# Router logits taken from x and gated y, with the norm applied afterwards, in a fused scan and expert kernel

### What does this kernel compute?

```python
# z = layernorm(x); u = silu(conv(in_proj(ctx)) + b)
delta = softplus(dt_proj @ dt_lo + dt_bias)
def step(state, xs):                      # over the 256 tokens of a sequence
    d_t, B_t, C_t, u_t = xs
    state = state * exp(d_t[..., None] * A) + (d_t * u_t)[..., None] * B_t[:, None, :]
    return state, einsum('ben,bn->be', state, C_t)
y = (y + D * u) * silu(z)
x = x + y
xn = layernorm(x)
logits = 30 * tanh((xn @ w_gate) / 30)
probs = softmax(logits); keep the top 2 of 8
out = x + sum_e (silu(xn @ w1[e]) * (xn @ w3[e])) @ w2[e] * weight[:, e]
```

### What was edited?

The logits are linear in xn, so they are taken as (x + y) times the gate's weights with their column means taken out, and multiplied by the norm's root afterwards. x is turned within the scan stage; gated y is already by columns. ScalarE makes the normed rows. In the scan stage TensorE sums the second half's product one step later, pair 1's projections come one step earlier, and most of the softplus correction goes from GpSimd to ScalarE; VectorE's delta and du of pair 0's second half go to GpSimd. The matmuls that list the slots' weights go behind the projections of slot 0. The diff, cut to its core:

```diff
@@ pool (GpSimd) @@
-            def round_one_plus(p, et): ...
-            def delta_middle(p, et, at): ...
+            def correction(n, exp, at):
+                pool.tensor_tensor(du[:, n], exp, du[:, n], ALU.subtract).then_inc(s_spp, 1)
+                pool.wait_ge(s_spp, at)
+            def delta_of_second_half():
...
+                pool.tensor_tensor(flat, du[:, 1], sp_ln[0][:, 1], ALU.add).then_inc(s_delta[1], 1)
+                pool.wait_ge(s_delta[1], 1)
+                pool.tensor_tensor(du[:, 1], flat, u[:, 1], ALU.mult).then_inc(s_du[1], 1)
...
-                        if n2 == 3:
-                            round_one_plus(1, 0)
                         if n2 == 4:
+                            for et in range(ET):
+                                pool.wait_ge(s_less, et + 1)
+                                correction(ET + et, sp_exp[1][:, et], 4 + et)
+                        if n2 == 5:
                             last_bc_part()
                             pool.wait_ge(s_bcr, 1)
-                            round_one_plus(1, 1)
-                        if n2 == 5:
-                            delta_middle(1, 0, 5)
-                            finish_delta(1, 0, 7)
+                            for et in range(ET):
+                                max_plus_ln(et)
                         if n2 == 6:
-                            delta_middle(1, 1, 7)
-                            finish_delta(1, 1, 9)
+                            finish_delta(0)
                         if n2 == 7:
+                            finish_delta(1)
                             gate_z(0)
@@ act (ScalarE) @@
                         if n2 == 3:
                             for et in range(ET):
                                 softplus_exp(1, et)
+                            for et in range(ET):
+                                one_plus_exp(et)
+                                less_one(et)
+                        if n2 in (N2 + 5, N2 + 7):
+                            x_columns((n2 - N2 - 5) // 2)
...
+            def normed_rows_of(g):
+                act.wait_ge(s_nmr, g + 1)
+                for t in range(g * TT, (g + 1) * TT):
+                    act.activation(xn[:, t], xs[:, t], ACT.Identity, scale=rstd2[:, t:t + 1],
+                                   bias=neg_mr2[:, t:t + 1]).then_inc(s_xn, 1)
@@ pe (TensorE) @@
+                def logits(g, bank):
+                    for t in range(g * TT, (g + 1) * TT):
+                        b, half = t % TT // 2, t % 2
+                        for k in range(HK):
+                            pe.matmul(ps[:, bank, t * E:(t + 1) * E], x_t[k][:, t * P:(t + 1) * P], wgc[:, k], ...)
+                        for et in range(ET):
+                            mm = pe.matmul(ps[:, bank, t * E:(t + 1) * E], yg[:, g * ET + et, b, half * P:(half + 1) * P],
+                                           wgc[:, et], ...)
+                    mm.then_inc(s_lg, 1)
...
                         if last and par and p == PAIRS - 1:
+                            pe.wait_ge(s_crow, n2 + 1)
+                            pe.wait_ge(s_xtc, HK * TG)
+                            logits(0, 7)
+                            sum_products(n2 - 1, 1)
                             pe.wait_ge(s_state, ET * n2 + 1)
                             turn_y(0)
-                            add_skip(p, False)
...
-                            if n2 == 1:
+                            if n2 == 0:
                                 x_proj(1)
-                            elif n2 == 2:
+                            elif n2 == 1:
                                 dt_proj(1)
+                            elif n2 in (N2 + 4, N2 + 6):
+                                turn_x((n2 - N2 - 4) // 2)
                             else:
                                 broadcast_c(*following)
-                            if n2 != N2:
-                                sum_products(i, par, n2, 0)
+                            if n2:
+                                sum_products(n2 - 1, 1)
...
                             if n2 == N2:
-                                sum_products(i, par, n2, 0)
-                            sum_products(i, par, n2, 1)
+                                pe.wait_ge(s_yg, ET)
+                                add_skip(1, True)
+                            sum_products(n2, 0)
...
-            turn_xn(0)
-            logits(0)
             turn_y(1)
-            turn_xn(1)
-            logits(1)
+            logits(1, 6)
...
                 project(s, e, 2, W3_AT, s_hid, s_up)
                 if s + 1 < NS:
                     turn_rows(s + 1)
+                if s == 0:
+                    list_slot_weights()
@@ dve (VectorE) @@
-                            if n2 == 2 and et == 0:
+                            if n2 == 0 and et == 1:
+                                make_u(2)
+                                make_u(3)
+                            if n2 == 1 and et == 0:
                                 bc_left(1)
...
-                            if n2 == 0 and et == 0:
-                                finish_delta(1)
...
-                for t in range(g * TT, (g + 1) * TT):
-                    dve.tensor_scalar(xn[:, t], xs[:, t], mv2[:, t, 0:1], rstd2[:, t:t + 1], ALU.subtract,
-                                      ALU.mult).then_inc(s_xn, 1)
+                dve.wait_ge(s_lg, g + 1)
+                dve.tensor_tensor(vals[:, tiles, 0:E], ps[:, bank, ...], rstd2[:, tiles]..., ALU.mult).then_inc(s_lsc, 1)
+                dve.scalar_tensor_tensor(neg_mr2[:, tiles], mv2[:, tiles, 0], -1.0, rstd2[:, tiles], ...).then_inc(s_nmr, 1)
...
             second_norm(0)
             gate_y(PAIRS - 1)
-            second_norm(1)
             dve.wait_ge(s_rconst, 18)
             choose(0)
-            normed_column(1, 1)
+            second_norm(1)
             choose(1)
```

More of the change, by code:

```diff
@@ L126, in xattn_ffn @@
         xn = u[:].rearrange("p n (h c) -> p (n h) c", c=H)
-        xnt = delta[:].rearrange("p n b l -> p (n b l)").rearrange("p (k t) -> p k t", k=HK)
+        neg_mr2 = sb("neg_mr2", [P, NT])
+        x_t = (delta[:, 0:2].rearrange("p n b l -> p (n b l)"), du[:, 0:2].rearrange("p n t -> p (n t)"))
         trim = sb("trim", [P, P], BF16)
@@ L224, in xattn_ffn @@
         s_spp = sem("softplus_gpsimd_steps")
-        s_delta = sem("delta_ready")
-        s_du = sem("du_ready")
+        s_one = sem("one_plus_exp_ready")
+        s_less = sem("one_plus_exp_less_one")
+        s_delta = [sem(f"delta_of_half_{et}_ready") for et in range(ET)]
+        s_du = [sem(f"du_of_half_{et}_ready") for et in range(ET)]
         s_ln1 = sem("ln1_steps")
@@ L247, in xattn_ffn @@
         s_xn = sem("xn_ready")
-        s_xt = sem("xn_turned")
-        s_xnt = sem("xnt_ready")
+        s_seed = sem("function_tables_loaded")
+        s_wsum = sem("router_columns_summed")
+        s_wgc = sem("router_weights_centred")
+        s_xtt = sem("x_turned")
+        s_xtc = sem("x_columns_copied")
+        s_nmr = sem("neg_mean_root_ready")
+        s_lsc = sem("logits_scaled")
         s_rconst = sem("router_constants_built")
@@ new lines, in delta_of_second_half @@
+            def delta_of_second_half():
+                exp, largest = sp_exp[0][:, 1], sp_max[0][:, 1]
+                flat = delta[:, 1].rearrange("p b l -> p (b l)")
+                pool.wait_ge(s_exp, 2)
+                pool.tensor_scalar(du[:, 1], exp, 1.0, -1.0, ALU.add, ALU.add).then_inc(s_spp, 1)
+                pool.wait_ge(s_spp, 1)
+                correction(1, exp, 2)
+                pool.wait_ge(s_max0, 2)
+                pool.tensor_tensor(du[:, 1], largest, du[:, 1], ALU.add).then_inc(s_spp, 1)
+                pool.wait_ge(s_spp, 3)
+                pool.wait_ge(s_ln, 2)
+                pool.tensor_tensor(flat, du[:, 1], sp_ln[0][:, 1], ALU.add).then_inc(s_delta[1], 1)
+                pool.wait_ge(s_delta[1], 1)
+                pool.tensor_tensor(du[:, 1], flat, u[:, 1], ALU.mult).then_inc(s_du[1], 1)
@@ new lines, in max_plus_ln, with finish_delta @@
+            def max_plus_ln(et):
+                pool.wait_ge(s_ln, ET + et + 1)
+                pool.wait_ge(s_max1, et + 1)
+                pool.tensor_tensor(sp_max[1][:, et], sp_max[1][:, et], sp_ln[1][:, et], ALU.add).then_inc(s_spp, 1)
+            def finish_delta(et):
+                n = ET + et
+                flat = delta[:, n].rearrange("p b l -> p (b l)")
+                pool.wait_ge(s_spp, 7)
+                pool.tensor_tensor(flat, du[:, n], sp_max[1][:, et], ALU.add).then_inc(s_delta[et], 1)
+                pool.wait_ge(s_delta[et], 2)
+                pool.tensor_tensor(du[:, n], flat, u[:, n], ALU.mult).then_inc(s_du[et], 1)
@@ L635, in decays @@
                                 softplus_exp(1, et)
+                            for et in range(ET):
+                                one_plus_exp(et)
+                                less_one(et)
                         if n2 == 4:
```

(99 more changed lines are left out.)

101 lines of the change are left out of this document (49 added, 52 removed).

### What did one profiled run look like?

How to read it: one execution, slowest core, us unless ns; L and a number is a source line. 1 busy time by engine, 2 the same in 40 slices (tenths; PEclk the granted TensorE clock), 3 DMA queues, 4 the chain that set the end, 5 groups by cost and what they waited for, 6 DMA issues and landing times.

```text
span 347.9 us, 3171 instructions
## 1 busy us (share of the span) xinstructions
PE 273.1 (79%) x897; PEld 141.0 (41%) x897; DVE 198.7 (57%) x299; ACT 127.9 (37%) x208; POOL 172.3 (50%) x137
## 2 busy tenths in 40 slices
PE   7997589667576868697340599999999999999940
PEld 2432123222232322244340346666666666666630
DVE  1669999998749999995749323232323232323300
ACT  1278358996415855531200011313131313131310
POOL 8066367899995676871001403444444443433231
PEclk9989899998969999999555589999999999999995
DMA  8200896000050000005660201232323232323124
GB/s 230 73 0 0 296 379 234 0 0 0 0 181 0 2 0 0 0 1 168 231 207 0 75 0 27 36 58 33 54 38 55 37 53 41 50 40 47 16 30 136
DMA packets 18160, 24.59 MB, mean 71 GB/s; under 512 B 2152, under 2 KB 13168, under 8 KB 18128
## 3 DMA queue, kind: packets, MB, share of 16 engines
q1 hardware_dynamic: 12128, 17.03, 15.0%
q0 software_dynamic: 4416, 6.03, 10.9%
q10 hardware_dynamic: 1600, 1.33, 1.1%
HBM read 19.02 MB, written 6.42 MB: 73 GB/s over the span
## 4 chain that ended last, share of the span: by engine, by line
PE 48%; DVE 21%; issue 13%; POOL 7%; ACT 4%; DMA 4%; POOLq 1%; DVEq 0%; ACTq 0%
PE ps L903 23%; PE ps L921 10%; DVE ps L1054 6%; POOL prod L453 5%; PE ps L803 3%; PE ps L913 3%; PE ps L720 3%; DVE ctx_pad L1062 2%; DMA sum_rows<-c_rows,index 2%; PE ps L864 2%; DMA channel<-in_channel_rows 2%; PE ps L895 2%; DVE du L1028 1%; DVE w_all L1062 1%; DVE u L980 1%
## 5 line engine op out<-in xcount | busy, mean ns | idle before, releaser
L803 PE MATMUL ps<-prod,ident 128*128 128x512 f32 x128 | 68.1, 658 | 29.1 <-POOL prod L453 28.4
L903 PE MATMUL ps<-w_all,c_rows 128*128 x184 | 89.2, 609 | 1.6 <-DVE c_rows L1205 1.6
L494 POOL DMA_INDIRECT sum_rows<-c_rows,index x23 | 36.4, 1584 | 83.0 <-ACT c_rows L692 77.3
L1205 DVE COPY c_rows<-ps 128x256 f32<-128x256 f32 x23 | 9.8, 425 | 92.2 <-PE ps L895 92.2
L678 ACT ACTIVATE prod<-ps 128x512 f32<-128x512 f32 x23 | 13.7, 597 | 116.6 <-PE ps L903 116.6
L601 ACT ACTIVATE w_all<-delta,neg_a 128x510 f32<-128x510 f32 x64 | 42.5, 712 | 27.1 <-DVE tapw L1062 13.5
L803 PEld LDWEIGHTS ps<-prod,ident 128*128 128x128 f32 x128 | 23.6, 201 | 62.4 <-POOL prod L453 42.6
L453 POOL TENSOR_TENSOR prod<-w_all,c_rows 128x1024 f32<-128x1024 f32 x16 | 38.3, 2400 | 14.0 <-DVE w_all L1062 14.0
L903 PEld LDWEIGHTS ps<-w_all,c_rows 128*128 128x128 f32 x184 | 34.0, 196 | 27.5 <-issue 26.4
L921 PE MATMUL ps<-w_all,c_rows 128*128 x184 | 43.6, 380 | 0.8 <-ACT c_rows L684 0.8
L1054 DVE TENSOR_TENSOR ps<-du,ps 128x1024 f32<-128x1024 f32 x32 | 38.7, 1211 | 7.8 <-PE ps L757 7.8
(11 more groups left out here) (186 smaller groups left out, 287.0 us busy)
## 6 DMA issues: line engine op xcount, KB each, us to landing
w_all<-in_w SPq DMA_DIRECT2D x24, 512.0 KB, 6.9
xs<-in_x ACTq DMA_DIRECT2D x2, 512.0 KB, 8.1
sum_rows<-xs SPq DMA_DIRECT2D x2, 512.0 KB, 2.8
normed_rows<-u SPq DMA_DIRECT2D x2, 512.0 KB, 3.3
u<-in_conv_w_t SPq DMA_DIRECT2D x1, 512.0 KB, 5.3
xg<-normed_rows,index POOLq DMA_INDIRECT x23, 2.8
sum_rows<-c_rows,index POOLq DMA_INDIRECT x23, 3.8
ctx_pad<-in_ctx_t ACTq DMA_DIRECT2D x1, 256.0 KB, 3.5
```

Of the source, the lines that this page charges most:

```text
L494: pool.indirect_dma_start(out=acc_rows, out_offset=bass.IndirectOffsetOnAxis(ap=index[:, s:s + 1], axis=0), in_=yo[:, s % 2], in_offset=No ...
L803: mm = pe.matmul(ps[:, et], ident[:], prod[:, et, j], start=opens and j == 0, stop=final and j == 1, skip_group_check=True)
L903: mm = pe.matmul(ps[:, bank + s % 2], xgt[:, s % 2, k * P:(k + 1) * P], w_all[:, bass.ds(e, 1), at + k * I:at + (k + 1) * I].rearrange("p ...
```

### What were the times without the change?

| what | value |
|---|---|
| median of 3 runs | 349.4 us (347.56 to 349.97) |
| the profiled execution's own time | 349.67 us |
| its span | 347.9 us |
| busy: PE, DVE, ACT, POOL | 273.1, 198.7, 127.9, 172.3 us |
| mean granted TensorE clock | 0.908 of full |
| product of state and C on POOL (L453), 16 of them | 2400 ns each |
| drive on DVE (L1054), scan (L1062) | 1211 and 2286 ns each |
| stretch 41 to 155 us (scan): DVE busy, POOL busy, granted clock | 104.77 us, 88.76 us, 0.94 |
| stretch 155 to 172 us: DVE busy, granted clock | 11.86 us, 0.77 |
| stretch 172 to 197 us: DVE busy, granted clock | 16.28 us, 0.50 |

### What happened to the run time?

The kernel now needs 4.5% less time.

The changed kernel took 333.64 us (median of 4 runs, 331.46 to 334.94) beside 349.23 us for the kernel before: a ratio of 0.955, with a 95% interval of 0.950 to 0.960, or 15.6 us less. The profiled executions have spans of 333.1 and 347.9 us. Cut at the first drive, the end of the last scan, VectorE's last choice, the index of the slots and the first projection of slot 0, the 14.8 us between them fall as follows.

What follows compares the result with a forecast made beforehand. VectorE was taken to set the scan stage's pace; scan stage -6.3 us, behind the last scan -6 and late weight list -0.7 sum to -13 us, from 349.4 to about 336.5 us, range 331 to 343.

Steps and rivals of the forecast that it cites:

- Work taken off VectorE: Scan stage: second half's delta and du move from VectorE to GpSimd, which waits for the first state then anyway; -3.4 us.
- The waits in the middle: Scan stage: with two roundings off GpSimd and TensorE one product further behind, VectorE's waits of some 8.5 us shrink.
- the new wait: Scan stage: du of the last half is finished behind the eighth pair of states' products; a wait of about 3.6 us.
- The early wait: Early in the scan stage: VectorE meets the projection of pair 1 sooner and waits about 2 us.
- Behind the last scan: Last scan to last choice: turns and copies of normed rows drop; last choice near 17.7 us instead of 23.7, -6 us.
- the doubled logits: Behind the last scan: twice the matmuls, 2.24 us becomes 4.5 at full clock, 3.55 becomes 7.1 at half.
- gated y's turn: Behind the last scan: turn_y(0), with the first batch of logits ahead of it, put 3.3 us behind the last scan.
- The gating of pair 1's y: Behind the last scan: gated y comes near 9.7 us.
- the second logits: Behind the last scan: gated y's turn and the second logits end between 15.3 and 19 us.
- The late weight list: Ahead of and in the slots: slot 0 starts some 1.8 us sooner, 1.1 us goes into the slots; -0.7 us.

### Why was the prediction right, and where its terms were off?

The kernel went from 349.2 to 333.6 us; 336.5 was forecast, with 331 to 343. The largest part of the 15.6 us comes from the scan stage, which VectorE's own work and waits set: between the first drive and the end of the last scan the trace shows 127.4 us before and 118.7 after, 8.7 of 14.8 us of span. The next part, 4.8 us, lies behind the last scan, and 2.25 us ahead of slot 0.

- **Work taken off VectorE.** It was argued that moving delta and du of the second half to GpSimd is worth their 3.4 us. VectorE has the two instructions, 3.4 us, less, and waits 0.28 us for GpSimd instead. With them put back on VectorE alone, the scan stage was 3.1 us longer (121.9 us) and the kernel took 336.1 us. The step held. That the sizes agree so well is in part luck: in that kernel a wait of 1.2 us came from pair 1's projection at half clock, and the two u's behind took 1.0 us less, as no GpSimd product stood beside them.
- **The waits in the middle.** It was argued that some 8.5 us of waits for TensorE's broadcasts would go and one of 3.6 us for du would come. They measured 8.3 us, and the new wait 3.63, where it was forecast: the products of pair 0's eighth pair of states end at 91.6 us, and pair 1's last du behind them at 94.2. The size was right, though the longest of the old waits, 5.09 us, held a sum that took 3.78 us at half clock in place of 1.98. Two reasons were given, two roundings less on GpSimd and the later sums on TensorE, and the first carries most: with pair 1's softplus on GpSimd as before, which also puts its delta and du a step earlier, the waits were 2.8 us more and the kernel took 335.8 us (amount and place were not separated); with TensorE's sums back in their own step they were 0.6 us more, and the kernel took 332.8 us, no slower than the changed one. GpSimd had 14.0 us of pair 1's softplus to do before (two roundings of 1.9 us and eight steps of about 1.27) and 10.2 after; its products alone take 4.7 of the 6.9 us of a step. With the old softplus its last product for pair 0 ended 2.0 us later, and VectorE waited 2.8 us more.
- **The early wait.** It was argued that VectorE would stand 2 us at pair 1's projection. It stood 0.18. The step that failed is the overlap: the prediction had VectorE meet the projection sooner and gave no working for the 2 us, but the change also puts the two u's of pair 1, from which it is made, ahead of the second scan, and 3.5 us of VectorE's own work, a scan and a drive, lie between them and the rounded rows. The projection took 2.68 us there, and in five other kernels 1.94 with no wait at all. The u's also took 2.29 us for the pair, against 3.42 before, as GpSimd's product was beside them only part of the time; with no product beside them they took 1.28. This term was mis-sized by 1.8 us, and the u's gained 1.1 us that were not in the sum. The move of the u's was not run by itself.
- **Behind the last scan.** The last choice was forecast 17.7 us behind the last scan, 6 us sooner than before; the trace has 18.8 us, 4.8 sooner. The terms were the right ones: without the turns and copies of normed rows, the last choice comes 2.5 us behind the root of the second half's norm in place of 8.2, and the doubled logits give part back. That nothing else shortened this end is read from the two traces; no kernel put the turns back by itself. With x's part of the logits left out the stage took 12.4 us and the kernel 329.45 us. The forecast put gated y's turn 3.3 us behind the last scan; it began 3.6 us behind, and the first addition, which waits for it, came 4.8 us behind. The clock had fallen to half within the first logits, at 145.5 us, and the sum that follows took 3.76 us in place of 1.9. In two kernels with the same order in which it fell only behind these logits, the addition came 3.2 and 3.5 us behind. The gating of pair 1's y, forecast near 9.7 us, ran from 9.4 to 10.7, and the second logits ended 18.2 us behind, within the 15.3 to 19 forecast but later than the 17.7 of the last choice: they ran almost wholly at half clock (0.53) and took 6.5 us. The term mis-sized is that clock. The kernel with the weight list early has the same program up to the last choice, and its stage took 15.8 us. In the other kernels with this order of work it took 17.2 and 18.7 us, so against the one trace of the kernel before, 4.8 us is the low end of this gain and 7.8 the high end.
- **The late weight list.** Forecast at -0.7 us, 1.8 gained and 1.1 paid inside the slots; the trace has -2.25 up to slot 0 and +0.25 behind it. With the list ahead of slot 0 again the first projection starts 7.34 us behind the index, with it late 5.05, so 2.3 are gained; to the second slot's projections 1.4 of them are left. Both terms were mis-sized. The list's 16 matmuls took 0.68 us, at full clock, and nearly all of the 0.85 us paid is that slot 0's first eight matmuls took 6.21 us in place of 5.37, more of them at half clock. The kernel with the list early took 334.9 us, with an interval that overlaps the changed kernel's.

By stages the forecast was -6.3, -6 and -0.7 us; measured were -8.7, -4.8 and -2.0, with +0.7 before the first drive, which no part of the forecast had and which varies between traces (the first drive came at 30.2 us in two of the other kernels, at 28.5 in four). The misses partly cancel: 2.4 and 1.3 us more gained than forecast, 1.2 and 0.7 us less.

Of the 8.7 us in the scan stage, 3.1 are delta and du off VectorE, 2.7 GpSimd's softplus, 0.6 the order of the sums (each by the kernel that undid it). The other 2.3 us were not isolated. The u's faster pair is 1.1 of them, and waits are 0.8: with both the softplus and the sums undone VectorE waited 7.5 us, before the change 8.3, where one sum ran longer at half clock.

### What carries over to other kernels?

Where one engine sets the pace at a steady step, price a change by what leaves that engine and by how much work each helper has per step beside its slack; a reordering of a third engine mostly decided, here, where a helper's backlog was felt. Work put ahead of the last link of a stage on an in-order engine has to be priced at both clock levels, and a sum postponed for slack in the middle costs at the end: here it saved 0.6 us of waits and then stood, with the logits, ahead of the turn that everything waited for, at a cost of 0.5 to 1.5 us. Before an engine is said to wait for a result, count what its own program holds between the making of the input and the use of the result: here a scan and a drive, 3.5 us, hid the projection that was priced at a wait of 2 us. And compare a stage between kernels only beside its clock: the same program took 15.8 and 18.8 us.

### What did the runs show of the hardware?

The same VectorE instruction took very different times beside GpSimd. In the kernel before, VectorE's delta and du of pair 0's second half stood beside the first of these lines, a product on GpSimd; the second is the pair of u's:

```profile
31.45 2.73 POOL L453 TENSOR_TENSOR prod<-w_all,c_rows 128x1024 f32<-128x1024 f32 x1 [2.53 <-DVE w_all L1062]
...
38.22 3.42 DVE L980 SCALAR_TENSOR_TENSOR u<-tanh_t,w_all 128x512 f32<-128x512 f32 x2
```

Delta, which began before the product, at 31.29 us, took 0.67 us; du, of the same shape, began at 31.99, took 2.73 us and ended 0.5 us behind it. The product, 2.35 us where nothing stood beside it, took 2.73 with delta at its start. The pair of u's, which read SBUF for both operands too, took 3.42 us with a product beside it nearly all the time (in the kernel before), 2.29 with one for its first half (in the changed kernel) and 1.28 with none (with delta and du on VectorE again). Drives and scans, which read PSUM for one operand, kept 1.2 and 2.29 us throughout. The Trainium skill, page "SBUF — State Buffer", section "SBUF: two separate sides", states that a VectorE instruction with two SBUF inputs and a GpSimd instruction that reads SBUF exclude each other on a shared pair of ports: the one that starts first has it for its whole instruction, and the other blocks. These rows agree with it: du, 0.67 us of work as delta shows, ended 0.5 us behind the product.

The granted clock fell to half while TensorE was busy without a gap, and came back while it was. The stages of the changed kernel behind its scans (busy time of PE, PEld, DVE, ACT and POOL, then the granted clock, the DMA share and GB/s):

```profile
142.90:145.50 2.60, 2.60 (x25) 2.51 (x23) 2.56 (x3) 1.22 (x2) 1.64 (x1) 1.00 0.00 0
145.50:152.50 7.00, 7.00 (x24) 4.83 (x24) 2.21 (x2) 0.00 (x0) 1.99 (x2) 0.51 0.01 2
152.50:158.00 5.50, 3.62 (x11) 1.36 (x9) 5.02 (x23) 2.53 (x4) 1.08 (x1) 1.00 0.27 97
```

TensorE was busy for all of 142.9 to 145.5 us at 2.4 GHz and for all of the 7.0 us after it at 1.2 GHz. In the kernel with the sums in their own step the same logits ran at full clock to their end (3.50 us busy of 3.50 at 1.00). The kernel with the weight list early has the same program up to the last choice as the changed one; its first logits ran at full clock to their end (3.60 us busy of 3.60 at 1.00, from 144.3 us), and so did the first 24 of the 32 matmuls of its second logits, which the changed kernel ran at 0.53. Its stage took 15.8 us and the changed kernel's 18.8.
